# Attention beside a routed feed-forward: a wait of SyncE moved by one head, and the loop over heads written out

### What does this kernel compute?

```python
def attention(x, w_qkv, b_qkv, w_out, b_out):
    q, k, v = split_heads(x @ w_qkv + b_qkv)            # 16 heads of 16
    q, k = apply_rope(q), apply_rope(k)
    w = softmax(einsum('bhqd,bhkd->bhqk', q, k * Dh ** -0.5), axis=-1)
    return merge_heads(einsum('bhqk,bhkd->bhqd', w, v)) @ w_out + b_out

def ffn(x, tile_sigs, W, b):
    idx = argmax(einsum('bsd,td->bst', x, sign(tile_sigs)), axis=-1)
    return (einsum('bsd,tde->bste', x, W) + b)[idx]      # the chosen expert's row

xn = layernorm(x)
out = x + attention(xn, ...) + ffn(xn, ...)
```

### Which lines change?

SyncE's wait for the scatters (ids_out) and its load of token_of stood ahead of its work for the first slot; they now stand behind that work, after the shift rows of slot 2 are issued. The function that runs a slot's work on TensorE, ScalarE and VectorE wrote out slots 0 to 3 and 28 to 31, and ran slots 4 to 27 as a loop of 6 rounds of 4 slots, with the semaphore counts computed from the loop's register; now all 32 slots are written out, with constant counts. SyncE and GpSimd had no such loop.

```diff
         def bodies(engine, slot_work):
 
-            for u in range(HEAD_BUFS):
-                slot_work(u, 0, u)
-            with engine.Fori(1, BODIES - 1) as i:
-                for u in range(HEAD_BUFS):
-                    slot_work(i * HEAD_BUFS + u, i, u)
-            for u in range(HEAD_BUFS):
-                slot_work(SLOTS - HEAD_BUFS + u, BODIES - 1, u)
+            for slot in range(SLOTS):
+                slot_work(slot, slot // HEAD_BUFS, slot % HEAD_BUFS)
 
         def known(slot, n):
 
@@ -1141,8 +1136,6 @@
             sp.wait_ge(ids_zero, 1)
             sp.dma_start(id_dram.rearrange("(p n) a -> p (n a)", p=P), no_ids[:]).then_inc(ids_zero_out, 16)
             load_shift(1, 1)
-            sp.wait_ge(ids_out, 16 * TILES)
-            sp.dma_start(token_of[:], id_dram.rearrange("(p n) a -> p (n a)", p=P)).then_inc(ids_in, 16)
             for slot in range(1, SLOTS):
                 i, u = divmod(slot - 1, HEAD_BUFS)
                 for c in ffn_tiles(slot - 1, i, u):
@@ -1159,6 +1152,9 @@
                 spread_rden(sp, slot - 1, rden, rden_t, rden_dram, rden_done, rden_out, rden_in, normed)
                 if slot + 1 < SLOTS:
                     load_shift(slot + 1, (slot + 1) % HEAD_BUFS)
+                if slot == 1:
+                    sp.wait_ge(ids_out, 16 * TILES)
+                    sp.dma_start(token_of[:], id_dram.rearrange("(p n) a -> p (n a)", p=P)).then_inc(ids_in, 16)
```

### What did one profiled run look like?

The page is one execution under the profiler, slowest core; times in us unless marked ns, Lnnn a source line. Parts: engine busy times, 40 slices in busy tenths (PEclk is TensorE's granted clock), DMA queues, the critical chain, the costliest instruction groups (busy, mean ns, idle before and its releaser), DMA issues. The chain is left out here.

```text
span 1539.0 us, 39159 instructions
## 1 busy us (share of the span) xinstructions
PE 1400.6 (91%) x13020; PEld 453.6 (29%) x13020; DVE 1223.2 (79%) x2624; ACT 1281.3 (83%) x1631; POOL 338.2 (22%) x421
## 2 busy tenths in 40 slices
PE   6786697799999899999999899989999999999999
PEld 3443122122222222222222222222222322222226
DVE  5776786598888788887888788878887888888803
ACT  4654587699999899998999899989998999988991
POOL 2565136100110011100110031001110211004661
PEclk9998598899999999999999999999999999999999
DMA  5453201211221112211221122111211122113443
GB/s 175 137 164 107 100 31 38 61 48 46 63 61 52 38 47 65 63 50 47 66 64 53 44 62 64 50 43 51 62 57 42 53 67 63 36 32 125 64 70 117
DMA packets 81277, 103.03 MB, mean 67 GB/s; under 512 B 24353, under 2 KB 64689, under 8 KB 80542
## 3 DMA queue, kind: packets, MB, share of 16 engines
q1 hardware_dynamic: 63180, 69.15, 13.7%
q0 software_dynamic: 13296, 27.35, 7.5%
q10 hardware_dynamic: 4578, 3.71, 0.9%
HBM read 69.84 MB, written 25.46 MB: 62 GB/s over the span
## 5 line engine op out<-in xcount | busy, mean ns | idle before, releaser
L1271 ACT ACTIVATE probs<-st_ps 128x1024 f32<-128x1024 f32 x1024 | 1017.9, 1038 | 38.9 <-PE st_ps L1485 21.7
L1298 DVE TENSOR_REDUCE chunk_max<-wide_ps 128x1 f32<-128x512 f32 x1234 | 819.8, 686 | 182.7 <-PE wide_ps L1475 174.0
L1500 PE MATMUL o_ps<-probs,vh 128*32 128x256 f32 x8192 | 664.7, 397 | 42.2 <-issue 16.8
L1485 PE MATMUL st_ps<-q_st,k_st 51*128 51x512 f16 x2048 | 640.8, 388 | 0.0
L1475 PE MATMUL wide_ps<-k_st,q_st 48*128 48x512 f16 x1234 | 441.1, 389 | 16.6 <-DVE chunk_max L1298 11.3
L1237 ACT ACTIVATE apart_abs<-wide_ps 128x512 f32<-128x512 f32 x371 | 225.1, 607 | 103.7 <-PE wide_ps L1475 90.8
L1475 PE MATMUL wide_ps<-f_st,q_st 48*128 48x512 f16 x742 | 289.5, 390 | 13.0 <-DVE chunk_max L1298 6.7
L1500 PEld LDWEIGHTS o_ps<-probs,vh 128*32 128x32 f32 x8192 | 162.3, 108 | 400.4 <-issue 331.8
L1304 DVE CUSTOM_DVE_ANT_0 fold_sum<-wide_ps,apart_abs 128x512 bf16<-128x512 f32 x371 | 252.5, 681 | 1.9 <-PE wide_ps L1475 1.9
L1475 PEld LDWEIGHTS wide_ps<-k_st,q_st 48*128 48x128 f16 x1234 | 111.5, 93 | 314.9 <-issue 209.0
L1175 POOL COPY vh<-v_sb 128x256 f32<-128x256 f32 x32 | 12.5, 396 | 811.6 <-ACT o_acc L1257 808.8
(11 more groups left out here) (150 smaller groups left out, 765.4 us busy)
## 6 DMA issues: line engine op xcount, KB each, us to landing
q_st<-qk_parts SPq DMA_DIRECT2D x192, 64.0 KB
k_st<-qk_parts SPq DMA_DIRECT2D x192, 64.0 KB
qk_parts<-parts SPq DMA_DIRECT2D x16, 512.0 KB, 3.5
ffn_sorted<-y_tile SPq DMA_DIRECT2D x40, 128.0 KB, 1.9
xn<-xn_sb SPq DMA_DIRECT2D x8, 512.0 KB, 3.3
o_t<-o_acc SPq DMA_DIRECT2D x128, 32.0 KB
rden_t<-rden SPq DMA_DIRECT2D x32, 128.0 KB, 2.7
v_sb<-in_L_attn_x_dram SPq DMA_DIRECT2D x4, 1024.0 KB, 10.1
```

Of the source, the lines that this page charges most:

```text
L1271: nc.scalar.activation(probs[kt % P_BUFS][:, half * (L // 2):(half + 1) * (L // 2)], st_ps[half][:], ACT.Exp, scale=scale).then_inc(exp_do ...
L1298: nc.vector.tensor_reduce(maxima[:, qt, j:j + 1], wide_ps[k % WIDE][:], AX_X, ALU.max).then_inc(wide_read, 1)
L1485: mm = nc.tensor.matmul(st_ps[half][:, c * 512:(c + 1) * 512].rearrange("p (c q) -> p c q", c=2), k_st[u][HALF:HALF + RA, kt * P:(kt + 1) ...
L1500: last = nc.tensor.matmul(o_ps[VW * c:VW * (c + 1), half * OQ:(half + 1) * OQ], vh[u][:, kt, :], probs[kt % P_BUFS][:, q:q + OQ], start=(k ...
```

### What were the times without the change?

| what | value |
|---|---|
| time, median of 3 runs | 1545.23 us (1542.56 to 1546.31) |
| the profiled execution: its time, its span | 1540.8 us, 1539.0 us |
| mean granted clock of TensorE | 0.963 |
| TensorE matmul, ScalarE, VectorE, GpSimd busy | 91%, 83%, 79%, 22% of the span |
| first and last copy to o_acc (end of slots 0 and 31) | 232.2 us, 1507.6 us |
| scatters of token numbers issued | 214.1 us to 253.6 us |

### What happened to the run time?

The kernel now needs 2.9% less time.

The changed kernel takes 1499.26 us (median of 4 runs, 1496.5 to 1502.28), the kernel before 1543.89 us beside it: a ratio of 0.9714, 95% interval 0.9685 to 0.9743. The profiled execution has a span of 1494.7 us (1539.0 before) and a mean granted clock of 0.979 (0.963 before).

The account below looks back on a forecast made before the run. TensorE was taken to bound the kernel through the heads, ScalarE close behind (91% and 83% of the span). Terms 18.6 + 4 + 16.8 + 10, about 49 us, less a little for buffers, gave 1498 us, range 1486 to 1514 us.

Parts of the forecast that it names:

- SyncE's wait: First two heads: TensorE's waits of 8.3 and 10.3 us go, 18.6 us, plus some 4 us of low clock behind the second.
- The returns of the loop: Loop over four heads: written out, it should run at the pace of the heads already straight, worth 22 to 27 us.
- The five gaps of 16.8 us: At each return of the four-head loop TensorE idles about 3.4 us with nothing to wait for; all 16.8 us go.
- the low clock behind the gaps: After the loop's returns: about 2.5 us lost behind the first gap, as a bound some 10 us behind all five.
- The other side: 24 heads as straight code: a 3.4 us fetch stall per head, 82 us against 49 saved, about 1578 us; slower 0.04.
- what the engines win back from their buffers: Whole kernel: a little taken off the summed saving of about 49 us, giving 1498 us.
- the time at which the token numbers come back: SyncE's moved read-back: token numbers return near 270 us, long before the first fetch needs them.

### Why was the prediction right, and where a term was too large?

The changed kernel was forecast at 1498 us, 1486 to 1514 us, and took 1499.26 us; the kernel before took 1543.89 us beside it.

**The main cause** is that two separate stalls of TensorE went. One came from a wait of SyncE, out of place in its fixed order, which delayed everything behind it; the other was the return of TensorE's own loop. With the wait moved alone the kernel took 1516.98 us, with the loop written out alone 1520.97 us, against 1545.82 us. In their traces the first saved 25.1 us by the end of slot 3 and nothing behind it, the second 20.6 us in slots 4 to 27 and nothing ahead of them. The full change has both: 24.3 and 20.5 us. (A slot is one head of one batch, and the loop ran slots 4 to 27.) The medians of the two parts alone gain 28.8 and 24.9 us, more than the traces give and more in sum than the full change; what that is was not found.

**SyncE's wait** was forecast at 22.6 us: 18.6 us of TensorE's waits and 4 us of low clock behind the second of them. By the end of slot 3 the gain was 24.3 us, of which 1.1 us was there before slot 1 began: 23.3 us. The mechanism was as told. SyncE stood until the scatters had ended at about 255 us while the output of the first slot lay ready from 232 us. Held up by the late den, VectorE and then TensorE waited some 8 us, and then 10.3 us for the shift rows of slot 2. VectorE had written these by 269.97 us, but SyncE issued them only at 283.75 us:

```profile
269.76 0.21 DVE L1337 COPY shift_rows<-wide_ps 48x128 f16<-48x128 f16 x1
```

Ahead of them SyncE waited 11.9 us for its store of the reciprocals, issued right behind 15 stack loads; in the changed kernel, with the last of those loads issued 7 us ahead of it, it waited 3.1 us. That the loads held the store is not shown: in the next slot of the changed kernel the last load was also issued 7 us ahead, and SyncE still waited 6.7 us.

The size came out near in part by luck. Behind the first wait, too, the clock was low, 0.53 over 6.6 us, which is 3.1 us of full speed:

```profile
264.40:271.00 6.60, 6.60 (x43) 1.31 (x47) 4.48 (x15) 3.75 (x5) 1.98 (x3) 0.53 0.44 126
```

The forecast put this at nothing. With it 25.7 us would have been due, and 23.3 us came; what took the other 2.4 us is open.

**The returns of the loop** were forecast to be worth 22 to 27 us, and slots 4 to 27 became 20.5 us shorter, below that range. The five gaps of 16.8 us were forecast to go, and went. That they are TensorE's own is shown by the changed kernel with the loop on TensorE alone, which took 1516.76 us and brought back 17.1 us of gaps and 20.4 us in slots 4 to 27, and by the loop on ScalarE and VectorE alone, which took 1505.25 us and cost 6.4 us there. That the cost lies at the return and not in looped code is shown by the changed kernel with slots 16 to 27 alone in a loop, so two returns in the place of five (1506.31 us): it had two gaps, and slots of 40.55 us between, the same as written out. As to what happens in a gap, the pages of the profile show code fetched again: with TensorE's loop the first instruction queue has 122 packets in the place of 102, with the loops of ScalarE and VectorE the second has 101 in the place of 58. The Trainium skill, "Runtime: NRT & Kernel Launch", section "Instruction fetch mechanics", says that prefetch is sequential, in blocks of 16 KiB, and that a taken branch out of the pages at hand must wait for a fetch of its target. The trace agrees for the first queue, where 0.33 MB more in 20 packets is 16.5 KB each, and in that no gap stands where the loop is entered or left; in the second queue the packets are half as large, 0.35 MB more in 43. The Trainium skill, "Advanced Engine Details and Errata", section "Control Flow Timing", gives about 108 ns for a compare-and-branch; the gaps here, 3.3 to 3.6 us, are thirty times that, so by that figure the branch itself is not the cost. That the engine waits for the fetch is the likeliest reading, but it was not isolated: a loop short enough to be held whole was not tried.

**The mis-sized term** is the low clock behind the gaps: 10 us forecast, 3.7 us found (20.5 us less 16.8 us). The forecast called it a bound, though five times the 2.5 us of its row would be 12.5 us, and put it into the sum whole. The lost work was sized rightly. The clock behind the five gaps was 0.78, 0.85, 0.84, 0.77 and 0.86 over 11.6, 11.7, 10.4, 12.5 and 12.4 us, which is 10.6 us of full speed. But not all of TensorE's lost time reaches the end, since in each slot it waits a little for the others anyway. Over slots 4 to 27 the two main waits of this kind are, in the kernel before (369.3:1353.3),

```profile
PE o_ps L1500 <- ACT o_acc L1257: 12.3, 23, 0.6
...
PE wide_ps L1475 <- DVE chunk_max L1298: 5.5, 7, 0.8
```

and in the changed one (344.98:1308.45)

```profile
PE o_ps L1496 <- ACT o_acc L1253: 15.2, 25, 0.7
PE wide_ps L1471 <- DVE chunk_max L1294: 9.4, 12, 0.8
```

They are 6.8 us shorter in the kernel before (8.3 us with two smaller ones), which is about what is missing between 10.6 and 3.7 us. One slot of the changed kernel shows it, at the place of the first return:

```profile
501.97 0.39 PE L1471 MATMUL wide_ps<-f_st,q_st 48*128 48x512 f16 x1 [0.79 <-DVE chunk_max L1294]
...
505.42 0.64 PE L1496 MATMUL o_ps<-probs,vh 128*32 128x256 f32 x8 [0.63 <-ACT o_acc L1253]
```

Behind the first return of the kernel before, a window of 4.6 us has the granted clock (third column from the end) at 0.50:

```profile
528.40:533.00 4.60, 4.60 (x32) 0.85 (x32) 1.67 (x3) 2.03 (x3) 0.00 (x0) 0.50 0.04 7
```

and in the timeline the same wait for the copy of the output is shorter:

```profile
534.22 0.64 PE L1500 MATMUL o_ps<-probs,vh 128*32 128x256 f32 x8 [0.24 <-ACT o_acc L1257]
```

The wait of 0.79 us is gone and that of 0.63 us is down to 0.24 us: 1.2 us of the 2.3 us lost at the lower level (1.2 GHz) are taken back, and 1.1 us are left. That is what the slot shows: from the end of slot 6 to that of slot 8 the kernel before took 84.77 us and the changed one 80.27 us, 4.5 us for a gap of 3.4 us.

**The other side**, that straight code would stall once per head, didn't come: no wait of TensorE on issue is left in the heads, and less code is fetched, 1.67 MB in the place of 2.00 MB. It stood on a gap that was seen at returns alone.

**The sum.** 49 us were forecast and 44.3 us came between the two spans. By its terms alone the forecast would have been 1496 us; some 2 us were taken off the saving for what the engines win back from their buffers, a guess with no row behind it. The saving was forecast at 47.2 us and was 44.6 us by the medians. The low clock behind the returns was 6 us too large; against that stood the guess, 0.7 us more from SyncE's part, the 1.1 us ahead of slot 1, and a kernel before that was 1.3 us faster in these runs than in those the forecast started from. That the time came within 1.3 us is in part luck. A small miss is the time at which the token numbers come back, 262 us and not 270 us; GpSimd then waited 9.3 us for them instead of 2.8 us, and no wait of TensorE is put down to that.

### What carries over to other kernels?

An engine that issues DMAs in a fixed order is a queue: look in the timeline for a wait that stands ahead of work which is already ready and doesn't need it, and put it behind. Idle time on "issue" that comes back at equal distances can be the return of a loop. Where the engine that sets the pace has one, its gaps are what writing it out gives at first (16.8 of 20.5 us here), while a loop on an engine beside it may be hidden. Work lost to a low clock is a bound and not the cost: take off the waits that the engine has in the same stretch when it runs at full speed, and look for the low clock behind every long wait, not behind one.

### What did the runs show of the hardware?

A return over a body of four heads stopped TensorE for 3.3 to 3.9 us, and cost 3.4 to 6.2 us in all. ScalarE and VectorE stood 2.4 and 2.6 us at their first one, 1.7 and 1.9 us more than at the same place in straight code. Entering a loop and leaving it showed no gap, and a program written out in full (TensorE's stream fetched in 102 packets of 16 KB) none either. Behind stalls of 3.3 to 3.6 us the granted clock fell to 0.50, sometimes from the first matmul on (1.08 us for eight), sometimes one group of matmuls later (0.64 us, then 1.08 us); in the kernel with two returns it stayed low once for about 10 us.
